# Turning the next block's x half a block earlier, with the PSUM copies on ScalarE, in a two-sequence recurrence

## The diff under test

The next block's x is transposed in half B of the block ahead (u = 5, 6) instead of in half A, for all blocks but the first. Each transpose has its own semaphore. ScalarE copies the two halves out of PSUM in two steps (u = 7, 8), and VectorE makes the f16 parts in two further steps of that half (u = 12 and 13). The layer's products begin one step earlier in half A (u = 8), and y and its high part follow at u = 13 and 14. In the first block all of it stays in half A: transposes at u = 4, 5, copies at u = 7, 8, parts at u = 9, 10, products from u = 10, y and its high part at u = 15.

```diff
-        FILL, FIRST_FILL, LAYERS, SEED = 2, 6, 8, 10
+        FILL, FIRST_FILL, LAYERS, FIRST_LAYERS, SEED = 2, 6, 7, 9, 10
...
-                done = nc.tensor.transpose(x_half[m], x_in[:, d], ident[:, :])
-                if m == 1:
-                    done.then_inc(s_xturn, 1)
+                nc.tensor.transpose(x_half[m], x_in[:, d], ident[:, :]).then_inc(s_xturned[m], 1)
...
+                    if first and u in (4, 5):
+                        turn_x_half(u - 4)
+                    if x_next and u in (5, 6):
+                        turn_x_half(u - 5)
                     if half == A and not last:
-                        if u in ((4, 5) if first else (5, 6)):
-                            turn_x_half(u % 2 if first else u - 5)
-                        if u == LAYERS + 1:
+                        layers = FIRST_LAYERS if first else LAYERS
+                        if u == layers + 1:
                             take(pe, s_xsplit, 1)
-                        if LAYERS < u <= LAYERS + 5:
+                        if layers < u <= layers + 5:
...
             for _ in range(NBLOCK - 2):
-                half_steps(B)
+                half_steps(B, x_next=True)
                 half_steps(A)
...
+            def keep_x_half(m):
+                if m == 0:
+                    kept[0] += 1
+                act.wait_ge(s_xturned[m], kept[0] - 1)
+                p = slice(m * (P // 2), (m + 1) * (P // 2))
+                nc.scalar.copy(cols(x_f[p, :, :, :]), x_half[m]).then_inc(s_xfree if m == 1 else s_xkeep, 1)
...
+                    if (first or x_next) and u in (7, 8):
+                        keep_x_half(u - 7)
...
-            def keep_x():
                 turned[0] += 1
-                dve.wait_ge(s_xturn, turned[0])
-                nc.vector.tensor_copy(cols(x_f[0:P // 2, :, :, :]), x_half[0]).then_inc(s_xkeep, 1)
-                nc.vector.tensor_copy(cols(x_f[P // 2:P, :, :, :]), x_half[1]).then_inc(s_xfree, 1)
...
-                nc.vector.tensor_copy(x_s[:, 0], x_turned).then_inc(s_own, 1)
+                nc.vector.tensor_copy(x_s[:, 0], x_turned).then_inc(s_xhigh, 1)
...
+                    if (first and u == 9) or (x_next and u == 12):
+                        split_x_high()
+                    if (first and u == 10) or (x_next and u == 13):
+                        split_x_low()
                     if half == B or last:
                         continue
-                    if u == 7:
-                        keep_x()
-                    if u == LAYERS:
-                        split_x_high()
-                    if u == LAYERS:
-                        split_x_low()
-                    if u == LAYERS + 6:
+                    if u == (15 if first else LAYERS + 6):
                         finish_y()
-                    if u == LAYERS + 7:
+                    if u == (15 if first else LAYERS + 7):
                         split_y_high()
```

More of the change, by code:

```diff
@@ L172, in cond_recurrence @@
         s_xturn = sem("s_xturn")
-        s_xkeep = sem("s_xkeep")
+        s_xkeep, s_xhigh = sem("s_xkeep"), sem("s_xhigh")
+        s_xturned = [sem("s_xturned0"), sem("s_xturned1")]
         s_xsplit = sem("s_xsplit")
@@ L408, in chain_step, with half_steps @@
                 done.then_inc(s_sum[half], 1)
-            def half_steps(half, first=False, last=False):
+            def half_steps(half, first=False, last=False, x_next=False):
                 for u in range(1 if first else 0, HALF):
@@ L436, in half_steps @@
                         pe.sem_clear(s_hlo[1 - half])
+                    if first and u in (4, 5):
+                        turn_x_half(u - 4)
+                    if x_next and u in (5, 6):
+                        turn_x_half(u - 5)
                     if half == A and not last:
-                        if u in ((4, 5) if first else (5, 6)):
-                            turn_x_half(u % 2 if first else u - 5)
-                        if u == LAYERS + 1:
+                        layers = FIRST_LAYERS if first else LAYERS
+                        if u == layers + 1:
                             take(pe, s_xsplit, 1)
-                        if LAYERS < u <= LAYERS + 5:
-                            begin, end = LAYER_SHARE[u - LAYERS - 1:u - LAYERS + 1]
+                        if layers < u <= layers + 5:
+                            begin, end = LAYER_SHARE[u - layers - 1:u - layers + 1]
                             product = layer_products(LAYER[begin:end])
-                        if u == LAYERS + 5:
+                        if u == layers + 5:
                             product.then_inc(s_ymm, 1)
@@ L613, in first_step, with half_block @@
                 nc.scalar.activation(h_rnd[:, 1], src, ACT.Tanh, scale=1.0 / SCALE).then_inc(s_hrnd[A], 1)
-            def half_block(half, first=False, last=False):
+            kept = [1]
+            def keep_x_half(m):
[4 more added lines that the diff above has]
+                nc.scalar.copy(cols(x_f[p, :, :, :]), x_half[m]).then_inc(s_xfree if m == 1 else s_xkeep, 1)
+            def half_block(half, first=False, last=False, x_next=False):
                 for u in range(1 if first else 0, HALF):
@@ L689, in _ @@
             for _ in range(NBLOCK - 2):
-                half_block(B)
+                half_block(B, x_next=True)
                 half_block(A)
@@ L703, in _ @@
             turned = [1]
-            def keep_x():
-                turned[0] += 1
-                dve.wait_ge(s_xturn, turned[0])
-                nc.vector.tensor_copy(cols(x_f[0:P // 2, :, :, :]), x_half[0]).then_inc(s_xkeep, 1)
-                nc.vector.tensor_copy(cols(x_f[P // 2:P, :, :, :]), x_half[1]).then_inc(s_xfree, 1)
             x_turned = x_f[:, :, :, :].rearrange("p t m b -> p m b t")
             def split_x_high():
+                turned[0] += 1
                 dve.wait_ge(s_xkeep, turned[0] - 1)
                 dve.wait_ge(s_xfree, turned[0])
-                nc.vector.tensor_copy(x_s[:, 0], x_turned).then_inc(s_own, 1)
+                nc.vector.tensor_copy(x_s[:, 0], x_turned).then_inc(s_xhigh, 1)
             def split_x_low():
-                dve.wait_ge(s_own, 1)
+                dve.wait_ge(s_xhigh, turned[0] - 1)
                 nc.vector.tensor_sub(x_s[:, 1], x_turned, x_s[:, 0]).then_inc(s_xsplit, 1)
@@ L729, in split_y_high @@
             def split_y_high():
-                dve.wait_ge(s_own, 2)
+                dve.wait_ge(s_own, 1)
                 nc.vector.tensor_copy(cols(y_s[:, 0]), cols(y_new[:, :, :, :])).then_inc(s_own, 1)
             def split_y_low():
-                take(dve, s_own, 3)
+                take(dve, s_own, 2)
                 nc.vector.tensor_sub(cols(y_s[:, 1]), cols(y_new[:, :, :, :]), cols(y_s[:, 0])).then_inc(s_ysplit, 1)
```

## The program it belongs to

```python
out = jnp.einsum('btc,bco->bto', x, layer)   # layer: base + low-rank part made from cond
y = x + (x + out)                            # _L0 returns x + out, and it is added to x
xW = jnp.einsum('ntd,dh->nth', y, Wx) + b
def step(prev_h, xw):
    next_h = jnp.tanh(prev_h @ Wh + xw)
    return (next_h, next_h)
result = y + h_t                             # all 1,024 states
```

## Where the time went without the edit

| what | before |
|---|---|
| time, median of 3 (lowest to highest) | 733.49 us (732.53 to 734.17) |
| the profiled execution: its time, its span | 733.06 us, 731.3 us |
| TensorE busy | 671.5 us, 92% of the span |
| ScalarE busy | 501.1 us, 69% |
| VectorE busy | 292.0 us, 40% |
| chain that ended last: TensorE, ScalarE | 78%, 14% of the span |

### Its profile

One profiled execution on the slowest core, in us unless ns is written; L12 is line 12 of the kernel. 1 busy time (PEld: TensorE's weight loads), 2 busy tenths in 40 slices (PEclk: granted clock), 3 DMA queues, 4 the chain that ended last, 5 costly groups with the idle time before them and its releaser, 6 DMA issues.

```text
span 731.3 us, 45991 instructions
## 1 busy us (share of the span) xinstructions
PE 671.5 (92%) x18840; PEld 629.5 (86%) x18840; DVE 292.0 (40%) x1579; ACT 501.1 (69%) x5151; POOL 6.2 (1%) x18
## 2 busy tenths in 40 slices
PE   6999999999999999999999999999999999999997
PEld 6888888888888888888888888888888888888886
DVE  6633344433343433444433344433443333344332
ACT  6766666666666666666666666666666666666665
POOL 3000000000000000000000000000000000000000
DMA  8000000000000000000000000000000000000000
GB/s 295 8 11 8 9 11 12 9 12 8 9 12 11 10 11 8 9 11 12 9 11 8 9 12 11 9 11 7 9 11 9 12 11 7 10 11 10 8 9 5
DMA packets 12262, 12.36 MB, mean 17 GB/s; under 512 B 1802, under 2 KB 11029, under 8 KB 12057
## 3 DMA queue, kind: packets, MB, share of 16 engines
q1 hardware_dynamic: 11979, 9.46, 4.3%
q0 software_dynamic: 64, 0.00, 0.0%
q10 hardware_dynamic: 14, 0.00, 0.0%
HBM read 7.36 MB, written 2.10 MB: 13 GB/s over the span
## 4 chain that ended last, share of the span: by engine, by line
PE 78%; ACT 14%; issue 5%; DMA 1%; SPq 1%; DVE 0%
PE acc L382 32%; PE acc L302 18%; ACT h_pre L587 14%; PE pre L382 9%; PE pre L302 6%; PE p_w L339 4%; PE pre L355 4%; PE p_w L327 2%; PE p_w L319 2%; DMA w_f<-w_dram 1%; PE pre L352 1%; SPq L232 0%; DVE w_s L862 0%; ACT w_s L647 0%; PE p_w L516 0%
## 5 line engine op out<-in xcount | busy, mean ns | idle before, releaser
L587 ACT ACTIVATE h_pre<-pre 128x2 f16<-128x2 f32 x2046 | 240.7, 170 | 220.5 <-PE pre L382 218.5
L382 PEld LDWEIGHTS acc<-h_pre,wh_s 128*128 128x128 f16 x7161 | 272.6, 105 | 76.8 <-issue 55.7
L382 PE MATMUL acc<-h_pre,wh_s 128*128 128x2 f16 x7161 | 335.5, 165 | 0.0
L762 DVE TENSOR_TENSOR h_lo<-p_f,h_pre 128x4 f16<-128x4 f32 x1024 | 165.8, 162 | 423.3 <-ACT p_f L593 418.4
L298 PEld LDWEIGHTS <-wh_s 128*128 128x128 f16 x3068 | 322.5, 105 | 13.2 <-DVE acc L757 0.4
L382 PE MATMUL pre<-h_rnd,wh_s 128*128 128x2 f16 x3066 | 225.7, 166 | 0.1
L382 PE MATMUL acc<-h_lo,wh_s 128*128 128x2 f16 x3069 | 223.5, 165 | 0.0
L302 PE MATMUL acc<-h_pre,wh_s 128*128 128x2 f16 x1023 | 168.1, 164 | 51.1
L597 ACT ACTIVATE h_f<-acc 128x4 f32<-128x4 f32 x1023 | 186.3, 182 | 0.4 <-PE acc L382 0.4
L595 ACT ACTIVATE h_rnd<-acc 128x4 f16<-128x4 f32 x1021 | 172.5, 169 | 0.0
L302 PE MATMUL acc<-h_lo,wh_s 128*128 128x2 f16 x1023 | 166.8, 163 | 0.0
(11 more groups left out here) (127 smaller groups left out, 238.1 us busy)
## 6 DMA issues: line engine op xcount, KB each, us to landing
w_f<-w_dram SPq DMA_DIRECT2D x8, 512.0 KB, 7.8
x_in<-x_dram SPq DMA_DIRECT2D x32, 64.0 KB, 2.3
out_dram<-o_row SPq DMA_DIRECT2D x63, 32.0 KB, 2.0
w_f<-w_dram SPq DMA_DIRECT2D x1, 256.0 KB, 4.4
base_f<-base_dram SPq DMA_DIRECT2D x1, 256.0 KB, 10.3
wh_f<-wh_dram SPq DMA_DIRECT2D x1, 256.0 KB, 10.5
wx_f<-wx_dram SPq DMA_DIRECT2D x1, 256.0 KB, 11.5
out_dram<-o_row SPq DMA_DIRECT2D x1, 30.0 KB, 2.2
```

Source lines behind the costliest of these rows:

```text
L382: return nc.tensor.matmul(dst, wh_s[:, pw, ki, mo * P:(mo + 1) * P], h[:, par, ki, :], start=False, stop=True, skip_group_check=True)
L587: nc.scalar.activation(h_pre[:, n % 2, m, :], src, func, scale=scale).then_inc(s_hpre[(n // HALF) % 2], 1)
L762: nc.vector.tensor_sub(h_lo[:, par].rearrange("p m b -> p (m b)"), p_f[:, 0:COLS], h_pre[:, par].rearrange("p m b -> p (m b)")).then_inc(s ...
```

## Timing with the edit

Change in run time: +1.2%.

The changed kernel took 742.03 us (median; 741.27 to 742.37) where the kernel before took 733.66 us beside it: 8.4 us slower, ratio 1.0116 with a 95% interval of 1.0103 to 1.0128. The forecast was 733.1 us, in a range of 731.8 to 734.5 us.

What follows compares the result with a forecast made beforehand. The prediction took a chain of 1,024 state steps that cannot overlap as the bound. From 733.5 us it took 0.4 us for VectorE's lateness and nothing for ScalarE or TensorE: 733.1 us, range 731.8 to 734.5.

Steps and rivals of the forecast that it cites:

- its sentence on TensorE: TensorE's two transposes move from half A to B, its sum stays; layer products start one step earlier, nothing ends sooner.
- The step on ScalarE: Two copies a block on ScalarE each hold its queue 0.16 us, less than the 0.21 us pause; h_pre on time.
- The rival of the prediction: Copy holds ScalarE 0.27 us, h_pre 0.06 us late twice a block: 3.7 us, 737.2 us; slower by over 0.2%: 0.15.
- side work that only moves: All side work costs the chain about 0.02 us a block; moving it wins 0.6 us, at most about 1.5 us.
- the clean beat: Time of one state step in a stretch of the chain without side work: 0.687 us.
- VectorE's lateness: In two steps of half A, VectorE's h_lo subtraction came 0.01 to 0.02 us late; removing this wins about 0.4 us.

## Afterwards

### Why the prediction was wrong

The main cause of the 8.4 us is on TensorE. The change starts the layer's products one step earlier in half A, at u = 8, and in that step two semaphore clears had always stood at the end. The products now stand behind them. Each clear holds the products back by 0.12 to 0.13 us: the gap between the last `h_lo` product and the first layer product was 0.09 us with neither clear in it, 0.21 with one and 0.34 with two. Moving both clears to a step without other work took the changed kernel from 8.4 us above the kernel before to 2.2 us above; moving the clears in front of the products in the kernel before, with nothing else changed, made that kernel 7.8 us slower.

The step of the prediction that failed first is its sentence on TensorE: it does "the same two transposes in two steps of B instead of A, so its sum stays", and the products start "one step earlier", so "nothing ends sooner". It counted matrix work, which indeed stayed (671.5 us before, 672.6 after), and looked only at what could end sooner. It did not ask what already stood at u = 8. The profile doesn't count such clears as busy; they stand in the code alone. At u = 8 of the kernel before they cost nothing that shows, since TensorE had only to wait for `h_pre` next: from the last `h_lo` products (381.51) to the next `h_pre` product (381.81) it had 0.30 us. Eight layer products behind the clears need that wait for themselves: their step took 0.72 us without the clears (382.53 - 381.81) and about 0.95 with them.

By the Trainium skill (Advanced Engine Details and Errata, Sequencer Loop) further engine instructions can be read and queued while a control instruction executes. The kernel before agrees as far as it goes, as behind the one wait and clear ahead of its products these began only 0.10 us after the `h_lo` products; but the products behind the two further clears began 0.25 us later than without them, so here the measurement decides.

The step on ScalarE failed by half. It said that a copy holds the queue for 0.16 us of a 0.21 us wait, so `h_pre` is on time. That was true of the copy that stays on partitions 0 to 63: it began 0.06 us after `h_f`, overlapping it. The copy that writes partitions 64 to 127 overlapped nothing: it began 0.21 us after `h_f`, when that had ended, and `h_pre` began 0.28 us after the copy, when it had ended too; two steps took 1.46 us where 1.37 is the beat. With the order of the copies turned round, the late start moved with the partitions. The row that the 0.16 us came from was one of a copy over all 128 partitions, so it couldn't show this. The Trainium skill (VectorE: DVE Perf Modes, Two Vector instructions with no wait between them) states for VectorE that an instruction whose output starts in another group of 32 partitions than the last output to that memory waits until all earlier ones have finished. ScalarE's rows agree with that, for the copy and for the `h_pre` behind it. But this copy is also the only one that writes other partitions than it reads (it reads 0 to 63), and no run here tells the two apart. Putting the copies back on VectorE with the clears left in place took the ratio from 1.0116 to 1.0093, with intervals that overlap; with the clears moved out of the way too, it went from 1.0030 to 0.9998, and these intervals don't meet: about 2.3 us.

The rival of the prediction was near this mechanism: a copy that holds ScalarE for its whole 0.27 us, 3.7 us in all. It had the right sign, but only one of two copies did so, and even the whole 3.7 us would have been under half of the loss.

What held: side work that only moves can win very little, since the clean beat left almost nothing to win. With both causes taken out the kernel took 733.22 us against 733.50, ratio 0.9998 with an interval of 0.9988 to 1.0008. The 0.4 us that VectorE's lateness was to give back, and the 0.4 us that the first block now loses, are both inside that interval and can't be told apart by it. The traces show both: the step at VectorE's low-part subtraction took 0.705 us in the mean of 28 blocks before and 0.687 with both causes out, and the first block's long step took 1.12 us where the beat is 0.69.

### What to carry to other kernels

Before work is moved to another step of a tight chain, list everything that already stands in that step on that engine, the semaphore instructions with it: the profile's busy time leaves them out. Here two clears cost nothing that shows while TensorE had only a wait of 0.30 us behind them, and about 6 us with products behind them; moving them to a step without other work took that cost away. When a copy is to fit into a pause by its start-to-start time, take that time from a copy that reads and writes the same partitions as the one that is planned. The copy to partitions 64 to 127 overlapped nothing here: it began when what came before it had ended, and what followed began when it had ended.

### What the runs showed of the hardware

Each semaphore clear ahead of TensorE's products delayed them by 0.12 to 0.13 us (gaps of 0.09, 0.21 and 0.34 us for neither, one and both), while one wait with its clear in the same place left the gap at 0.09 us. Why that one is hidden and the others are not, no run here shows.

On ScalarE, a copy whose output began at partition 64 didn't overlap the instructions around it that write from partition 0: starts 0.21 us apart on the one side and 0.28 us on the other, against 0.05 to 0.06 us from `h_f` to the copy that stays on partitions 0 to 63. Whether it is the start of its output or the way from partitions 0 to 63 to others that does this, no run here shows.
